# Projections by one level of Strassen, and bf16 column products for the memory's denominators

## The chip, the cores and the metric

The kernel runs on all eight cores of one Trainium2 chip. Each core works on its own two sequences and its own feed-forward group, with no exchange between cores. The metric is the device time of the slowest core in microseconds (us).

## The reference

For each core: x is 2 sequences x 2048 tokens x 1024 features in float32.

```python
n = layernorm(x)
q, k, v = n @ Wq.T, n @ Wk.T, n @ Wv.T          # 4 heads of 256
attn = softmax(where(causal, q k^T, min)) v
sq = elu(q) + 1
A_mem = (sq @ mem) / (sq @ z + 1e-6)             # mem 256x256, z 256x1 per head
g = sigmoid(betas)
x = x + (g * A_mem + (1 - g) * attn) @ Wo.T + bo
h1 = layernorm(x) @ W1[core].T + b1              # 1024 -> 4096, no nonlinearity
x = x + h1 @ W2[core].T + b2
```

The feed-forward part is linear, so the kernel first folds W2 W1 into one 1024x1024 matrix. Float32 operands of TensorE are split into a bf16 high and a bf16 low part, and a product is the three matmuls high-high, high-low and low-high.

## The kernel before

Four stages follow one another on every engine: setup (the fold), projections, attention, and a tail. Each engine runs its own program, written out by hand, and the programs meet only at semaphores. There is no planner. SP issues the loads in program order, POOL issues stores and makes sums, ACT evicts and casts the high parts, DVE subtracts the low parts, TensorE (PE) multiplies.

**Setup** (`setup_sync` to `setup_gpsimd`, lines 334 to 548) runs 64 steps: two column halves of W2 W1, 32 chunks each. A step is 24 matmuls into eight PSUM banks (L515). For each step SP loads 512 KB of w1 (L339) and 256 KB of w2 (L343), ACT casts both (L389, L391), DVE subtracts both (L433, L437) and adds the bias product (L451). Buffers are double. In between, every second step loads 512 KB of a projection weight into `wsin` (L365) and splits it into the resident regions `ra` and `rb` (L399, L475); Wo goes to DRAM. At step 34 SP issues `load_xt(e, 0)`, the eight loads of the first token block's transposed input (L303). Between the halves the banks are evicted and two statistics broadcasts are made (`stat_pe`, L284).

**Projections** (lines 595 to 815) loop over 8 blocks of 512 tokens, and in each over 24 output tiles of 128x512: 8 of q, 8 of k, 8 of v. A tile is 8 chunks x 3 matmuls of 128x128x512 (L765) into bank T % 4. ACT casts it (L632), DVE subtracts the low part (L682), POOL stores (L798, L805). For the q tiles ACT also takes the exponential (L637), and DVE and ACT make `elu + 1` and its split (L691, L694, L612, L653). `a_mem` (L724) multiplies it with the memory: 12 matmuls (L736), and one fp32 product (L743) of all-ones with `zb`, which DVE made from z (L701, L706). ACT copies this denominator (L619), DVE takes the reciprocal of 128x512 (L659) and multiplies (L665), and POOL stores (L787). Beside this the next block is normalised: `stat_tile` (L253), `ln_sub` (L222), `ln_hi`, `ln_lo`. The banks are given back by `bank_free` (L571). At the end SP loads head 0 into `ra`.

**Attention** (864 on) works through 8 heads; its scores (L1046) run some 20 tiles ahead of the value product (L1083). DVE subtracts the maximum (L997) and the low part of the probabilities (L1011), POOL sums them (L1124). PE also makes 128-column products of both types there, and one-column fp32 products (L1096). The **tail** does the output projection (L1317), layernorm and the folded product (L1337).

Of the kernel before, what the change touches and what calls it, by code (L numbers as in the profile page):

```python
# [7 lines left out]
BF16 = mybir.dt.bfloat16  # L8
# [18 lines left out]
def _build_nc():  # L27
# [31 lines left out]
    m_s = dram("m_s", [128, 2, NCH, D], dt=BF16)  # L59

# [77 lines left out]
    ld_xt = sem("ld_xt")  # L138
    dve_xc = sem("dve_xc")
    dve_ln = sem("dve_ln")  # L140
    act_lnh = sem("act_lnh")
    dve_lnl = sem("dve_lnl")
# [4 lines left out]
    dve_lo = sem("dve_lo")  # L147
    dve_e = sem("dve_e")
    dve_sq = sem("dve_sq")
    act_sqh = sem("act_sqh")  # L150
    dve_sql = sem("dve_sql")
    dve_t = sem("dve_t")
# [6 lines left out]
    st_am = [sem(f"st_am{i}") for i in range(4)]  # L159
# [47 lines left out]

    ea = ExitStack()
    ln0 = sb(ea, "ln0", 8192, BF16)
    memhl = sb(ea, "memhl", 4096, BF16)  # L210
    mB = [sb(ea, f"mB{i}", 512) for i in range(2)]
    rB = [sb(ea, f"rB{i}", 512) for i in range(2)]
    xT = sb(ea, "xT", 4096)
    xnat = sb(ea, "xnat", 1024)
    bst = sb(ea, "bst", 12)
    mv = [sb(ea, f"mv{i}", 8) for i in range(2)]
    sd1 = [sb(ea, f"sd1_{i}", 4) for i in range(2)]
    rs1 = [sb(ea, f"rs1_{i}", 4) for i in range(2)]

    def ln_sub(e, m, c, lnt):  # L222
        e.wait_ge(ld_xt, 128 * (m + 1))
        e.wait_ge(act_sb, 2 * (m + 1))
        e.tensor_tensor(xT[:, c * 512:c * 512 + 512],
                        xT[:, c * 512:c * 512 + 512], mB[m % 2][:],
                        op=OP.subtract).then_inc(dve_xc, 1)
        e.wait_ge(dve_xc, 8 * m + c + 1)
        e.tensor_tensor(xT[:, c * 512:c * 512 + 512],
                        xT[:, c * 512:c * 512 + 512], rB[m % 2][:],  # L230
                        op=OP.mult).then_inc(dve_ln, 1)

    def ln_hi(e, m, c, lnt):
        e.wait_ge(dve_ln, 8 * m + c + 1)
        if m >= 2:
# [1249 lines left out]
```

## Time and profile before

| | us |
|---|---|
| median of 3 runs | 3454.31 |
| lowest and highest of them | 3035.23, 3604.91 |
| profiled execution, own time | 3049.88 |
| its span, slowest core | 3048.3 |
| spans of the eight cores | 3021.1 to 3048.3 |
| PE busy | 2993.2 |
| DVE busy | 1748.6 |
| ACT busy | 1025.2 |
| POOL busy | 966.6 |
| setup, projections, attention, tail: start of each | 0, 390, 1510, 2350 |

The span is from the first instruction to the last on the slowest core. Busy times are of one engine; they overlap, and an engine that is not the bottleneck may rest at no cost. The starts of the stages are the first matmul of each stage, rounded.

### The profile page before, as it was taken

The numbers are of one execution on the slowest core, as the hardware profiler recorded it, in microseconds if no ns is written. First come the engines' busy times: TensorE is split into PE (matmuls) and PEld (weight loads), VectorE is DVE, ScalarE is ACT, GpSimd is POOL, SyncE is SP. The second block draws the span as 40 slices with busy tenths as digits, with TensorE's granted clock in tenths as the row PEclk, the third lists the DMA queues.
The fourth block names the chain that finished last, engine by engine and source line by source line (L and its number), as shares of the span: only waits on it lengthen the run. The fifth ranks groups of instructions, "written<-read, shape, count | busy, mean of one in ns | idle before, by whom it ended". The sixth has DMA issues, their size and how long they took to land.

```text
span 3048.3 us, 45116 instructions; the slowest of 8 cores (3021.1 to 3048.3 us)
## 1 busy us (share of the span) xinstructions
PE 2993.2 (98%) x14704; PEld 1454.3 (48%) x14704; DVE 1748.6 (57%) x2540; ACT 1025.2 (34%) x1861; POOL 966.6 (32%) x992
## 2 busy tenths in 40 slices
PE   8989999999999999999999999999998999999998
PEld 3444444444444444444455555555554444444443
DVE  5556664636364645535288888888887343323332
ACT  3334431222222221212166666666664111101110
POOL 0000022121212121121146667656767332223221
PEclk8899999999999999999999999999999999999999
DMA  7777833132323232212442333223324322222101
GB/s 209 200 222 198 239 110 113 65 109 70 107 69 108 71 109 80 90 59 67 155 141 70 108 101 133 76 90 119 117 93 127 99 83 77 77 80 76 52 18 49
DMA packets 102646, 322.91 MB, mean 106 GB/s; under 512 B 14864, under 2 KB 16144, under 8 KB 96016
## 3 DMA queue, kind: packets, MB, share of 16 engines
q1 hardware_dynamic: 73360, 227.73, 24.4%
q0 software_dynamic: 29056, 92.30, 8.9%
q8 instruction: 121, 1.98, 0.3%
q14 instruction: 109, 0.89, 0.1%
HBM read 210.93 MB, written 109.05 MB: 105 GB/s over the span
## 4 chain that ended last, share of the span: by engine, by line
PE 95%; DVE 1%; issue 1%; POOL 1%; DMA 0%; ACT 0%; SPq 0%; DVEq 0%; ACTq 0%; POOLq 0%
PE pb L765 33%; PE pb L1046 11%; PE pb L515 11%; PE pb L1083 11%; PE pb L1317 11%; PE pb L1337 11%; PE pb L736 3%; PE pb L1063 1%; PE pb L1105 1%; PE pb L743 1%; PE pb L1096 1%; POOL ssac L1390 1%; DVE pring L1011 1%; DMA w1f<-w 0%; PE pb L1026 0%
## 5 line engine op out<-in xcount | busy, mean ns | idle before, releaser
L765 PE MATMUL pb<-ln,ra 128*128 128x512 bf16 x2560 | 644.4, 380 | 0.0
L1124 POOL TENSOR_TENSOR psr<-psr,sring 128x512 f32<-128x512 f32 (+3 forms) x288 | 351.4, 1220 | 206.5 <-ACT sring L948 196.2
L682 DVE TENSOR_TENSOR qst<-pb,qst 128x512 bf16<-128x512 f32 x192 | 132.7, 691 | 484.9 <-ACT qst L632 336.7
L765 PEld LDWEIGHTS pb<-ln,ra 128*128 128x128 bf16 x2560 | 251.2, 98 | 310.9 <-issue 21.0
L515 PE MATMUL pb<-w2hl,w1hl 128*128 128x512 bf16 x1536 | 359.6, 401 | 21.1 <-DVE w2hl L437 20.4
L632 ACT CAST qst<-pb 128x512 bf16<-128x512 f32 x192 | 112.6, 586 | 687.6 <-PE pb L765 687.6
L765 PE MATMUL pb<-rb,ln 128*128 128x512 bf16 x1536 | 332.8, 379 | 0.0
L1011 DVE TENSOR_TENSOR pring<-sring,pring 128x512 bf16<-128x512 f32 (+1 forms) x320 | 319.9, 1000 | 0.0
L798 POOL DMA_DIRECT2D qk_s<-qst x128 | 88.1, 688 | 654.9 <-DVE qst L682 654.9
L1337 PE MATMUL pb<-ln,rb 128*128 128x512 bf16 x1344 | 293.5, 379 | 0.0
L515 PEld LDWEIGHTS pb<-w2hl,w1hl 128*128 128x128 bf16 x1536 | 156.2, 102 | 223.6 <-issue 103.7
L765 PEld LDWEIGHTS pb<-rb,ln 128*128 128x128 bf16 x1536 | 150.3, 98 | 181.2
L971 DVE TENSOR_TENSOR mxr<-pb,mxr 128x512 f32<-128x512 f32 (+3 forms) x288 | 171.5, 595 | 103.9 <-ACT sring L935 102.9
L935 ACT COPY sring<-pb 128x512 f32<-128x512 f32 (+1 forms) x320 | 166.8, 521 | 177.9 <-PE pb L1046 81.6
L1083 PE MATMUL pb<-pring,rb 128*128 128x512 bf16 (+2 forms) x960 | 204.7, 351 | 5.8 <-DVE pring L1011 4.9
L1337 PEld LDWEIGHTS pb<-ln,rb 128*128 128x128 bf16 x1344 | 131.5, 98 | 163.3 <-issue 8.0
L946 ACT ACTIVATE pring<-sring 128x512 bf16<-128x512 f32 (+1 forms) x320 | 182.2, 569 | 76.7 <-DVE sring L997 69.1
L1083 PE MATMUL pb<-pring,ra 128*128 128x512 bf16 (+2 forms) x960 | 204.8, 350 | 0.5 <-DVE pring L1011 0.5
L1046 PE MATMUL pb<-rb 128*128 128x512 bf16 (+2 forms) x960 | 205.1, 350 | 0.0
L1046 PE MATMUL pb<-ra 128*128 128x512 bf16 (+2 forms) x960 | 201.1, 349 | 0.2 <-DVE mxr L971 0.2
L765 PE MATMUL pb<-ln,rb 128*128 128x512 bf16 x512 | 194.0, 379 | 0.0
L997 DVE TENSOR_TENSOR sring<-sring,pb 128x512 f32<-128x512 f32 (+1 forms) x320 | 190.2, 594 | 0.0
(120 smaller groups left out, 3710.4 us busy)
## 6 DMA issues: line engine op xcount, KB each, us to landing
w1f<-w SPq DMA_DIRECT2D x64, 512.0 KB, 4.0
qk_s<-qst POOLq DMA_DIRECT2D x128, 256.0 KB, 2.5
w2f<-w2t SPq DMA_DIRECT2D x64, 256.0 KB, 4.4
xnat<-x SPq DMA_DIRECT2D x32, 512.0 KB, 4.3
xT<-xt SPq DMA_DIRECT2D x64, 256.0 KB, 8.1
am_s<-amb POOLq DMA_DIRECT2D x64, 256.0 KB, 4.0
v_s<-qst POOLq DMA_DIRECT2D x128, 128.0 KB, 2.4
ra<-qk_s SPq DMA_DIRECT2D x16, 1024.0 KB, 12.0
```

The lines of the kernel that those rows point to most:

```text
L515: inst = e.matmul(pb[it][:], a_, b_, start=(c == 0 and p == 0), stop=(c == NI - 1 and p == 2))
L765: inst = e.matmul(pb[T % 4][:], st_, mv_, start=(c == 0 and p == 0), stop=(c == NCH - 1 and p == 2))
L935: e.copy(sl(g, c0), pb[g % 3][:, c0:512]).then_inc(act_s, 1)
L946: e.activation(pl(g, 0, c0), sl(g, c0), AF.Exp).then_inc(act_ph, 1)
L971: e.tensor_tensor(mx[:, c0:512], pb[g % 3][:, c0:512], mx[:, c0:512], op=OP.max).then_inc(dve_mx, 1)
L997: e.tensor_tensor(sl(g, c0), sl(g, c0), pb[(3, 7)[n % 2]][:, c0:512], op=OP.subtract).then_inc(dve_sub, 1)
L1011: e.tensor_tensor(pl(g, 1, c0), sl(g, c0), pl(g, 0, c0), op=OP.subtract).then_inc(dve_pl, 1)
L1046: inst = e.matmul(pb[g % 3][:, c0:512], reg[:, ko:ko + 128], reg[:, qo + c0:qo + 512], start=(c == 0 and p == 0), stop=(c == 1 and p == 2 ...
L1083: inst = e.matmul(pb[4 + c][:, c0:512], reg[:, vo:vo + 128], pl(g, p % 2, c0), start=(i == 0 and p == 0), stop=(g == LAST[n] and p == 2))
L1124: e.tensor_tensor(ps[:, c0:512], ps[:, c0:512], sl(g, c0), op=OP.add).then_inc(pool_sum, 1)
L1317: inst = e.matmul(bank[:], ra[:, so:so + 128], reg[:, mo:mo + 512], start=(c == 0 and p == 0), stop=(c == NCH - 1 and p == 2))
L1337: inst = e.matmul(bank[:], rb[:, so:so + 128], ln_tile(n, p % 2, c), start=(c == 0 and p == 0), stop=(c == NCH - 1 and p == 2))
```

## The change

**Projections.** The eight blocks become four passes (`NP`) of two blocks (two blocks are the two column halves of the right-hand matrix, the two halves of the 1024 features are the inner split). One level of Strassen makes seven products instead of eight: a pass has 84 tiles, 7 products for each of 4 output groups of q, of k and of v, and a tile is 4 chunks x 3 = 12 matmuls. The operands of the products are sums of quarters, made on POOL, cast on ACT, and subtracted on DVE (`set_sum`, `set_hi`, `set_lo`), through a ring of four. Row sums of the next pass are made while the 28 value tiles run, one product ahead, into eight homes for seven sums. Weight sums are made once: the value ones and two groups in setup, six groups in pass 0; they are stored to DRAM and loaded again in passes 1 to 3, a group of 7 tiles ahead.

**Outputs.** ACT copies 4 of 7 products to SBUF parts, DVE adds or subtracts 8 times per 7 tiles from PSUM; four outputs are done at products 3 to 6. Their low parts are subtracted on POOL for q and k, on DVE for v. `elu` is now ReLU(-q), then Exp(-that) on ACT.

**Denominators.** z is split in bf16 (`zhl`). The product is 16 matmuls of one or two columns, DVE adds, adds 1e-6 and takes the reciprocal of 128x4, and four fp32 broadcasts spread it one tile later.

**Setup.** w1 has three buffers, the transposed input of two blocks is loaded one piece per step (24 to 39), four statistics broadcasts are made between the halves, row sums of the first pass stand in steps 58 to 63. Wo is split in pass 1. `ra` and `rb` are allocated after the projections and take the place of their buffers.

```diff
-        for n in range(NBLK):
-            for i in range(24):
...
+    NP = NBLK // 2
+    NTL = 84 * NP
+    PROD = (1, 2, 3, 6, 5, 4, 7)
+    COPIES = ((0, 3), (2,), (1,), (), (), (), ())
+    ADDS = ((), ((3, OP.subtract),), ((3, OP.add),), ((3, OP.add),),
+            ((1, OP.add), (0, OP.subtract)), ((2, OP.add), (0, OP.add)),
+            ((0, OP.add),))
...
+    def set_sum(e, st, i):
...
+        if v >= 4:
+            e.wait_ge(dve_cl, lo_of_sum[v - 4])
+        e.tensor_tensor(shaped(st, tmp[v % 4][:]), quarter(st, i, 0),
+                        quarter(st, i, 1), op=op).then_inc(pool_cs, 1)
...
+    def set_lo(e, st, i):
+        src = set_src(e, st, i)
+        e.wait_ge(act_ch, BASE[st] + i + 1)
+        e.tensor_tensor(shaped(st, target(st, i, 1)), src,
+                        shaped(st, target(st, i, 0)), op=OP.subtract
+                        ).then_inc(dve_cl, 1)
...
+    def items_at(n):
+        out = []
+        for st, first in ((("V", 0), 6), (("V", 1), 15), (("V", 2), 24),
+                          (("V", 3), 33), (("W", 0), 42), (("W", 1), 51)):
+            if first <= n < first + 7:
+                out.append((st, n - first))
+        for i in range(28):
+            if n == (58 + i // 5 if i < 25 else 63):
+                out.append((("X", 0), i))
+        return out
...
-            if n == 34:
-                load_xt(e, 0)
-        load_xt(e, 1)
+            if 24 <= n < 40:
+                load_xt(e, (n - 24) // 8, n % 8)
...
+    def bank_free(e, T):
...
+            k = tile_at(T - 4)[2]
+            if COPIES[k]:
+                e.wait_ge(act_c, CA[T - 4])
+            if ADDS[k]:
+                e.wait_ge(dve_c, CD[T - 4])
...
+    def mem_at(T):
...
+        if 7 <= q < 35 and q % 7 in (2, 5):
+            return 8 * p + 2 * (q // 7 - 1) + (q % 7) // 5
...
+    RAW_AT = (3, 3, 4, 4, 5, 5, 6)
+    def raw_items(T, lag):
+        out = []
+        for g in range(2, 8):
+            for k in range(7):
+                if T == 7 * (g - 1) + RAW_AT[k] + lag:
+                    out.append((("W", g), k))
+        return out
...
+    STAT_AT = (9, 11, 13, 15, 17, 19, 21, 23)
...
+            if p >= 1 and 7 <= q <= 42 and q % 7 == 0:
+                e.wait_ge(pe_qkv, T)
+                load_group(p, q // 7 + 1)
...
+            if p + 1 < NP:
+                if 4 <= q < 20:
+                    m = 2 * (p + 1) + (q - 4) // 8
+                    load_xt(e, m, (q - 4) % 8)
...
+                if q in STAT_AT[:7]:
+                    load_xn(e, 8 * (p + 1) + STAT_AT.index(q) + 1)
...
+            if q == 66 and p == NP - 1:
+                head_zero(e)
...
-            e.wait_ge(dve_t, 2 * a + 2)
-            e.matmul(pb[6][:], onesf[:], zb[h % 2][:], start=True,
-                     stop=True).then_inc(pe_am, 1)
+            for t in range(4):
+                for k in range(2):
+                    z = 4 * h + 2 * k
+                    e.matmul(pb[6][:, 2 * t:2 * t + 2],
+                             sqhl[2 * n + k][:, t * 128:t * 128 + 128],
+                             zhl[:, z:z + 2], start=(k == 0), stop=False)
+                    inst = e.matmul(
+                        pb[6][:, 2 * t:2 * t + 1],
+                        sqhl[2 * n + k][:, 512 + t * 128:640 + t * 128],
+                        zhl[:, z:z + 1], start=False, stop=(k == 1))
+            inst.then_inc(pe_am, 1)
...
+            for c in range(4):
+                for s_ in range(3):
...
+            a = mem_at(T - 1)
+            if a is not None:
+                e.wait_ge(dve_rz, a + 1)
+                for t in range(4):
+                    inst = e.matmul(pb[6][:, t * 128:t * 128 + 128],
+                                    dcz[:, 8 + t:9 + t].broadcast_to(
+                                        [128, 128]),
+                                    idnf[:], start=True, stop=True)
+                inst.then_inc(pe_rz, 1)
```

In a tile, DVE's program runs in this order: the denominator's three operations of the last tile's memory product, the memory output of the one before, the additions from PSUM, `elu`'s last operation of two tiles ago, v's low part, `set_lo`, the statistics tile or the two layernorm operations (tiles 36 to 51).

## Rows read from the trace of the kernel before

**Rows 1.** The head of the page: the span, and busy us (share) xinstructions.

```profile
span 3048.3 us, 45116 instructions; the slowest of 8 cores (3021.1 to 3048.3 us)
PE 2993.2 (98%) x14704; PEld 1454.3 (48%) x14704; DVE 1748.6 (57%) x2540; ACT 1025.2 (34%) x1861; POOL 966.6 (32%) x992
```

**Rows 2.** The chain of waits, shares of the span by line.

```profile
by line: PE pb L765 32.7%; PE pb L1046 11.3%; PE pb L515 11.3%; PE pb L1083 10.9%; PE pb L1317 10.6%; PE pb L1337 10.5%; PE pb L736 2.7%; PE pb L1063 1.0%; issue 1.0%; PE pb L1105 0.9%; PE pb L743 0.9%; PE pb L1096 0.8%; POOL ssac L1390 0.6
```

**Rows 3.** Windows of the span: late fold, projections, a piece of attention.

```profile
core 6: us, PE busy (x) PEld busy (x) DVE busy (x) ACT busy (x) POOL busy (x), PEclk, DMA share, GB/s
230.00:382.00 152.00, 152.00 (x696) 68.35 (x694) 100.49 (x123) 61.16 (x79) 4.83 (x7) 0.99 0.78 219
390.00:1510.00 1120.00, 1120.00 (x5172) 515.15 (x5173) 568.03 (x790) 258.53 (x440) 215.65 (x320) 1.00 0.28 90
...
1600.00:1700.00 100.00, 99.78 (x595) 57.41 (x594) 85.38 (x138) 64.22 (x133) 66.50 (x55) 0.99 0.33 106
```

**Rows 4.** A piece of the chain: start us, us, what.

```profile
459.89 82.88 PE pb L765 x384
```

**Rows 5.** Timeline of PE in the projections: start us, us, engine line op.

```profile
413.96 2.75 PE L736 MATMUL pb<-sqhl,memhl 128*128 128x512 bf16 x12
416.55 1.02 PE L743 MATMUL pb<-zb,onesf 128*128 128x512 f32 x2
417.41 5.34 PE L765 MATMUL pb<-ln,ra 128*128 128x512 bf16 x24
422.59 1.05 PE L284 MATMUL pb<-idnf,rs 128*128 128x128 f32 x8
```

**Rows 6.** Timeline of PE in attention, where its products are small.

```profile
1642.34 0.50 PE L1083 MATMUL pb<-pring,ra 128*128 128x128 bf16 x6
1642.67 1.00 PE L1096 MATMUL pb<-onesf,psr 128*128 128x1 f32 x8
1643.54 1.46 PE L1046 MATMUL pb<-rb 128*128 128x512 bf16 x6
```

**Rows 7.** Timeline of the fold's middle, all engines: in brackets the idle time ahead.

```profile
209.01 7.86 SPq L303 DMA_DIRECT2D xT<-xt  x8
...
226.74 1.04 ACT L389 CAST w1hl<-w1f 128x1024 bf16<-128x1024 f32 x1 [10.27 <-DMA w1f<-w]
...
229.86 4.40 PE L515 MATMUL pb<-w2hl,w1hl 128*128 128x512 bf16 x10 [8.93 <-DVE w2hl L437]
```

**Rows 8.** Groups of instructions by form: busy us, mean ns | idle before.

```profile
L1124 POOL TENSOR_TENSOR psr<-psr,sring 128x512 f32<-128x512 f32 x192 | 269.1, 1402 | 132.4 <-ACT sring L948 124.5 <-POOL psr L1124 0.9
L1011 DVE TENSOR_TENSOR pring<-sring,pring 128x512 bf16<-128x512 f32 x224 | 255.9, 1142 | 0.0
...
L997 DVE TENSOR_TENSOR sring<-sring,pb 128x512 f32<-128x512 f32 x224 | 151.0, 674 | 0.0
...
L659 DVE RECIPROCAL denb<-denb 128x512 f32<-128x512 f32 x32 | 107.1, 3347 | 9.2 <-ACT denb L619 9.2
...
L798 POOL DMA_DIRECT2D qk_s<-qst x128 | 88.1, 688 | 654.9 <-DVE qst L682 654.9
```

**Rows 9.** Timeline of DVE and POOL in attention.

```profile
1563.03 1.27 POOL L1124 TENSOR_TENSOR psr<-psr,sring 128x512 f32<-128x512 f32 x1 [1.45 <-ACT sring L948]
1563.24 1.60 DVE L1011 TENSOR_TENSOR pring<-sring,pring 128x512 bf16<-128x512 f32 x1
```

**Rows 10.** Timeline of DVE in one step late in the fold.

```profile
357.66 1.23 DVE L433 TENSOR_TENSOR w1hl<-w1f,w1hl 128x1024 bf16<-128x1024 f32 x1 [2.69 <-ACT w1hl L389]
...
358.80 0.68 DVE L437 TENSOR_TENSOR w2hl<-w2f,w2hl 128x512 bf16<-128x512 f32 x1
...
359.40 0.74 DVE L451 SCALAR_TENSOR_TENSOR bacc<-w2f,b1s,bacc 128x512 f32<-128x512 f32 x1
```

**Rows 11.** DMA: SP's queue (packets, MB, share), and one load's time to landing.

```profile
q1 hardware_dynamic: 73360, 227.73, 24.4%
...
xnat<-x SPq DMA_DIRECT2D x32, 512.0 KB, 4.3
```

More of the change, by code:

```diff
@@ L158, in _build_nc @@
     st_qkv = [sem(f"st_qkv{i}") for i in range(4)]
-    st_am = [sem(f"st_am{i}") for i in range(4)]
+    st_am = [sem(f"st_am{i}") for i in range(2)]
     ld_qk = [sem(f"ld_qk{i}") for i in range(2)]
@@ L218, in _build_nc, with tile_at @@
     rs1 = [sb(ea, f"rs1_{i}", 4) for i in range(2)]
[L222 to L223 removed]
+    wost = wraw[:, 1024:2048].bitcast(BF16)
+    def tile_at(T):
+        q = T % 84
+        if q < 56:
+            return q // 28, q // 7 % 4, q % 7
+        return 2, (q - 56) % 4, (q - 56) // 4
+    CA, CD = [], []
+    for T in range(NTL):
+        k = tile_at(T)[2]
+        CA.append((CA[-1] if CA else 0) + len(COPIES[k]))
+        CD.append((CD[-1] if CD else 0) + len(ADDS[k]))
@@ new lines, in _build_nc @@
+    SETS = ([("V", c) for c in range(4)] + [("W", 0), ("W", 1), ("X", 0)]
+            + [("W", g) for g in range(2, 8)]
+            + [("X", p) for p in range(1, NP)])
+    BASE, SBASE = {}, {}
+    lo_of_sum = []
+    tot = 0
+    for st_ in SETS:
+        BASE[st_], SBASE[st_] = tot, len(lo_of_sum)
+        tab, rep_ = (B_SUM, 4) if st_[0] == "X" else (A_SUM, 1)
+        for i in range(7 * rep_):
+            if tab[PROD[i // rep_]][1] is not None:
+                lo_of_sum.append(tot + 1)
+            tot += 1
@@ new lines, in end_of, with sum_no, quarter @@
+    def end_of(st):
+        return BASE[st] + (28 if st[0] == "X" else 7)
+    def sum_no(st, i):
+        tab, r = (B_SUM, 4) if st[0] == "X" else (A_SUM, 1)
+        if tab[PROD[i // r]][1] is None:
+            return None
+        return SBASE[st] + sum(tab[PROD[x // r]][1] is not None
+                               for x in range(i))
+    def quarter(st, i, side):
+        if st[0] == "X":
+            k, n = B_SUM[PROD[i // 4]][side]
+            o = (8 * n + 4 * k + i % 4) * 512
+            return xT[:, o:o + 512]
+        m, k = A_SUM[PROD[i]][side]
+        if st[0] == "V":
+            o = k * 1024 + m * 512
+            return wraw[:, o:o + 512]
+        return wraw[:].rearrange("p (k c m o) -> p k m c o", k=2, c=4,
+                                 m=2)[:, k, m]
@@ L1395, in _build_nc @@
     e4.close()
+    er.close()
     def on_sync(e):
```

862 lines of the change are left out of this document (550 added, 312 removed).

## The prediction

> **What bounds the kernel now.** I read the page's head first: PE is busy 2993.2 of 3048.3 us [rows 1]. The chain of waits by line then gives 32.7% of the span to the projections' matmuls (L765), 2.7% and 0.9% to the memory's products (L736, L743) and almost nothing to other engines [rows 2]. The windows by stage show where the others have room: in the projections (390 to 1510 us) PE never rests, DVE is busy 568 of 1120 us, ACT 259, POOL 216, DMA 0.28; in the fold ahead of them (230 to 382 us) DVE is at 100 of 152 us and DMA at 0.78 [rows 3]. So the projections cost what their matmuls cost, and a saving there counts in full as long as the extra work put on DVE, POOL and DMA stays behind PE.
>
> The PE rows give prices. A chain piece of 384 matmuls takes 82.88 us [rows 4]: 0.2158 us each. A memory product is 12 such matmuls, 2.59 us (413.96 to 416.55), then one fp32 product over 512 columns, 0.86 us to the next start; four fp32 broadcasts of 128 columns (L284) are recorded at 1.05 us against that product's 1.02, so I count them at 0.89 [rows 5].
>
> **The change on PE.** Before: 8 blocks x 24 tiles x 24 = 4608 matmuls. After: 4 passes x 84 tiles x 12 = 4032, seven products for eight. Removed: 576 x 0.2158 = 124.3 us.
>
> Added, in each of 32 memory products: 16 bf16 matmuls of one or two columns, each with its own 128-column weight load, and four fp32 broadcasts for one fp32 product over 512 columns (0.89 for 0.86 us, 1 us in all). No row shows a bf16 product of so few columns. The nearest are six bf16 products of 128 columns with their weight loads, 0.33 us or 0.055 us each, and eight fp32 passes of one column, 0.87 us or 0.109 us each [rows 6]. The fp32 passes load fp32 weights; these load bf16 ones, so I take 0.055: 512 x 0.055 = 28 us. Ends: 0 (if loads hid entirely) and 56 us. The Trainium skill (TensorE: Matmul & The Clock Gate, Back-to-back issue gap) gives a sustained 81 ns for a weight load with a 128-column matmul; our row says 55 ns. By the page's figure the term would be an estimated 41 us.
>
> PE alone: -124.3 + 28 + 1 = -95 us.
>
> **The fold's middle.** Before, eight loads of the transposed input go out in one burst at 209.0 us, the next weight cast waits 10.27 us for its DMA, and PE stands 8.93 us [rows 7]. The change sends one such load per step and gives the weights a third buffer. I take the 8.9 us as gone. Four statistics broadcasts instead of two now stand before bank 4 is reused, 2 x 0.89 us, partly in gaps that PE has there anyway: +1. Sum -8 us; ends -10 and +2 (new 1 MB raw loads queue ahead of the weights).
>
> **The fold's end: DVE against POOL.** This is the first place where the change costs. Row sums are now made on POOL (two SBUF operands), split by ACT, and subtracted on DVE (two SBUF operands). In the attention stage a DVE operation with both operands in SBUF (L1011) averages 1142 ns where one of the same size with a PSUM operand (L997) takes 674; POOL's own operation averages 1402 [rows 8]. The timeline tells why: POOL works from 1563.03 for 1.27 us, the DVE operation that starts at 1563.24 ends at 1564.84, that is, it waits for POOL and then takes its 0.6 to 0.7 us [rows 9]. The two take turns.
>
> 28 row-sum pieces of the first pass stand in steps 58 to 63. A step's fixed DVE work is 1.14 + 0.60 + 0.74 = 2.48 us (the starts 357.66, 358.80 and 359.40) [rows 10], all with two SBUF operands; a piece adds 0.60. Up to the weights of step 63: 5 x 2.48 + 1.74 + 25 x 0.60 = 29.1 us. POOL makes 17 to 20 sums by then, of which its ring of four lets 4 be done ahead: 13 to 16 x 1.27 = 16.5 to 20.3 us. Taken in turns that is 46 to 49 us. PE comes to step 63 at 6 x 5.18 = 31.1 us, and DVE starts 1.2 us into that: 29.9 us. So PE waits 16 to 19 us; I take 16. Ends: 0 if the turns are not strict, 22.
>
> **Pass 0 of the projections.** Until tile 49 the weights' sums are made here too. Per tile of 2.59 us in tiles 38 to 42: DVE has 10 layernorm and 7 split operations (17 x 0.60) and 6 additions from PSUM (6 x 0.60, which take no turn), POOL 5 sums and 4 splits (9 x 1.27). In turns 10.2 + 11.4 = 21.6 us against 13.0: DVE falls 8.6 us behind. Four PSUM banks let it be three tiles (7.8 us) late, so the first burst costs PE 1 us; two easier tiles give back 1.6, and the second burst (45 to 49) costs 7. In the query groups (26.9 us of PE: 7 x 2.59 + 2 x 4.36) POOL's 13 operations and 8 issues (688 ns, [rows 8]) fill 22 to 26 us: 1 us. Together 9 us, ends 0 and 22.
>
> **Passes 1 to 3.** The waits that are new sit on the broadcast (PE, behind DVE's three small operations, in the tile after each memory product) and on four-bank release by act_c and dve_c. Both have a tile or more in hand: behind DVE's broadcast wait stand only two to four operations of 0.6 us, within 4.36 + 2.59 - 0.9 us. The 32 reciprocals of 3.35 us (L659) are gone [rows 8]. In the value tiles 72 to 79 DVE has 8 x 4 x 0.60 us plus 6 turns of some 0.9 us, 24.6 for 20.7: 4 us late of 7.8, no stall.
>
> DMA: weights are now read from DRAM in passes 1 to 3. In a query group of 26.9 us: 1.8 MB of weights, 1.0 of stores, 1.0 of memory output, 1.8 + 1.7 of input for the next pass, 7.3 MB or 271 GB/s. The queue that moved 227.73 MB in 24.4% of the span did 306 GB/s while busy [rows 11]; the highest long window held 219 GB/s at 0.78 [rows 3]. SP issues these in order, and a statistics load (4.3 us, [rows 11]) waits behind the weight group, then DVE waits for it. By the landing times worked through tile by tile (a group of 1.8 MB is some 8 us, and has 18 to 27) it just fits: 4 us for both passes. In pass 3, 6 MB for head 0 (issued at tile 66) stand ahead of the last value product's weights (tile 76): within these 4. Ends: 0 and, at 219 GB/s, 7.3/0.219 - 26.9 = 6.4 us in 3 groups of 2 passes, 38 us.
>
> The attention and tail are untouched; only ra and rb lie elsewhere.
>
> **Sum.** -95 - 8 + 16 + 9 + 4 = -74 us. The profiled execution's own time is 3049.9 us (span 3048.3 plus 1.6), so 2976 us. It stands 0.5% above the lowest run, 3035.2, and well below the median of the three, 3454.3; I predict an execution like the profiled one, since nothing in the trace works at the median's pace. -74 us is -2.4%, close to the 2% (61 us, that is 2989 us) that a measurement of this kernel can about tell from no change.
>
> **Rivals.**
> *The engines keep up.* Turns cost nothing at the fold's end and in pass 0, DMA lands in time: 2976 - 16 - 9 - 4 = 2947 us. For it: in 1600 to 1700 us DVE was 85% and POOL 67% busy, and PE was busy for 99.78 of 100 us [rows 3]. Against it: [rows 9]. Chance 0.15.
> *DMA decides in the query groups.* At the fold's rate each of six groups is 6.4 us late: 2976 - 4 + 38 = 3010 us. For it: all eight cores read at once. Against it: the queue's 306 GB/s. Chance 0.2.
> *Small products pace at the fp32 row*, 0.109 us: 2976 + 28 = 3004 us. Against it: bf16 weights. Chance 0.07. By the page's 81 ns this would be an estimated 2989 us.
> *The broadcast wait: slower than before.* Each of 32 memory products has PE wait for DVE's reduce, add and reciprocal one tile later. If DVE, in order and behind a statistics tile whose load is late or behind turns, is over 5 us behind there, PE pays all beyond it, 32 times. It decides from 74/32 = 2.3 us each; at 4 us, 2976 + 128 = 3104 us. For it: the statistics tiles stand at odd tiles 9 to 23, among those products. Against it: DVE is at 17 of 27 us in these groups. Chance 0.13.
> Forecast: 0.45.
>
> **How the numbers follow.** The likeliest case has its own range, 2955 to 3000. With the first rival below, and DMA and the small products above, the 8 in 10 go from 2943 to 3040. Faster by over 2% (below 2989): 0.75 of the forecast, all of the first rival, a little of the DMA one: 0.53. Slower by over 2% (above 3111): the upper half of the broadcast rival and what I have not thought of: 0.11. Within: 0.36.
>
> **What would show it.** In the changed profile: 4032 matmuls of the projections at 0.216 us; the small products near 0.9 us per memory product; no 8.9 us hole in the fold's middle; PE idle of some 16 us in the last six steps of the fold, released by DVE's weight split; DVE splits longer than 680 ns where POOL sums run; pass 0 some 9 us longer than pass 3; PE idle in passes 1 and 2 under 5 us. Wrong would be: PE idle released by DVE's reciprocal in front of the broadcasts, waits for weight groups, or no idle at all at the fold's end.

## The result and the profile after

The changed kernel takes 3029.07 us (median of 20 runs) and the kernel before 3040.26 us, measured again beside it. The ratio is 0.9963 [0.9953, 0.9972]: 11 us faster, 0.4%, which the interval separates from none and the 2% bound does not. The forecast was -74 us. Some medians here and below are raised by executions in which one die ran at a lower clock (the 3454.31 us at the top is one); the ratios leave them out, which leaves x9 and x11 one time each and x12 two.

The head of the page of the changed kernel, slowest core 3, answers to [rows 1]:

```profile
span 3027.7 us, 49575 instructions; the slowest of 8 cores (2990.4 to 3027.7 us)
...
PE 2898.9 (96%) x14832; PEld 1429.0 (47%) x14832; DVE 1904.9 (63%) x2778; ACT 1214.7 (40%) x2225; POOL 1397.4 (46%) x1344
```

PE's busy time fell from 2993.2 to 2898.9 us, by 94, and the time in which it rests rose from 55 to 129 us. In the chain of waits (answering to [rows 2]) PE has 79% now, and the rest is spread over every other engine.

```profile
PE 79%; DVE 6%; DMA 5%; issue 4%; POOL 3%; ACT 2%; DVEq 0%; ACTq 0%; SPq 0%; POOLq 0%
```

The windows of core 3 (answering to [rows 3]): late fold, projections, then pass 0, pass 1 and pass 2 alone.

```profile
core 3: us, PE busy (x) PEld busy (x) DVE busy (x) ACT busy (x) POOL busy (x), PEclk, DMA share, GB/s
230.00:382.00 152.00, 134.66 (x617) 60.28 (x616) 127.97 (x147) 63.22 (x98) 56.46 (x38) 0.98 0.56 177
390.00:1510.00 1120.00, 1049.29 (x5351) 500.14 (x5350) 693.81 (x997) 449.57 (x785) 555.30 (x600) 0.97 0.54 180
404.00:722.00 318.00, 271.93 (x1332) 127.72 (x1329) 222.69 (x298) 131.04 (x233) 175.99 (x179) 0.94 0.53 172
722.00:994.00 272.00, 259.94 (x1326) 123.88 (x1325) 183.06 (x262) 115.72 (x197) 136.60 (x149) 0.97 0.62 205
994.00:1260.00 266.00, 256.03 (x1321) 122.72 (x1318) 172.20 (x253) 109.07 (x190) 135.06 (x149) 0.99 0.52 171
```

**Where the time went.** I compare core 3 with core 3, since the profile before is of core 6, whose fold ran partly at a lower clock (a mean granted clock of 0.92 up to 390 us, core 3's 0.98 up to 368 us).

| core 3, us | before | forecast | after |
|---|---|---|---|
| projections start | 368.1 | 376 | 374.3 |
| their length | 1119.4 | 1037 | 1108.4 |
| attention and tail | 1541.0 | 1541 | 1545.0 |

The fold's sum came out near the forecast; the projections missed by 71 us (core 4: 58; over all cores they take 1086 to 1109 us, 1098.5 in the mean). Attention and tail are the same work before and after, and their times go with the granted clock: 1545 us at a mean of 0.98 on core 3 of the changed kernel, 1525 us at 1.00 on its core 4. A pass has 84 x 2.59 us of tiles, 8 x 2.59 us of memory products, their small products and broadcasts (8 x 1.3) and four statistics broadcasts, 252.2 us of matmul work at full rate. The windows show 318, 272 and 266 us: PE idle 46, 12 and 10, and another 20, 8 and 4 in which it is busy and yet does less, which is where the granted clock is 0.94, 0.97 and 0.99. The last piece, from pass 3's first memory product on, has no work for a next pass, and is 225 us in every run: 223 of work.

The cores also lie further apart than before, and the metric is the slowest of eight. Over the times that the ratio counts, the slowest core of the changed kernel spans 3026.4 us in the mean and the average core 3008.6, 18 us less; in the kernel before, as measured beside the experiments, the two are 4 to 8 us apart, and in x1 to x8 below 9 to 13. So some 5 to 10 us of what is missing is this spread, whose cause is not shown.

The waits of PE from 400 to 1483 us (waits, total us, times, longest):

```profile
engine line waited for: us in total, times, longest us
PE pb L1105 <- POOL sqr L1214: 19.7, 14, 6.5
PE pb L1105 <- DVE amb L1033: 15.3, 3, 5.4
PE pb L1163 <- DVE dcz L1024: 13.9, 5, 6.7
PE pb L469 <- ACT xqf L479: 6.7, 2, 4.6
PE pb L1152 <- DVE eb L1050: 5.6, 2, 2.9
```

PE is idle 70.4 us there, and half of it, 35.0 us, stands at the memory product (L1105), for its input or its bank. The next are the broadcast (L1163) and the statistics (L469): PE stops wherever it takes something that DVE, POOL or ACT makes with little in hand. One such place, timeline of all engines:

```profile
428.58 1.16 POOL L1185 TENSOR_TENSOR qst<-cs,qst 128x512 bf16<-128x512 f32 x1 [2.94 <-ACT qst L971]
429.07 1.21 DVE L1061 SCALAR_TENSOR_TENSOR sqf<-cs,eb 128x512 f32<-128x512 f32 x1
430.90 2.37 POOL L1214 TENSOR_TENSOR sqr<-sqf,sqr 128x512 bf16<-128x512 f32 x2
432.27 1.55 DVE L1061 SCALAR_TENSOR_TENSOR sqf<-cs,eb 128x512 f32<-128x512 f32 x1 [0.67 <-POOL sqr L1214]
432.42 4.30 PE L1105 MATMUL pb<-sqr,memhl 128*128 128x512 bf16 x12 [2.74 <-POOL sqr L1214]
434.38 0.15 PEld L1105 LDWEIGHTS pb<-sqr,memhl 128*128 128x128 bf16 x1 [0.28 <-issue]
434.80 0.15 PEld L1105 LDWEIGHTS pb<-sqr,memhl 128*128 128x128 bf16 x1 [0.27 <-issue]
```

Two things are to be seen. POOL's last row for the memory product ends at 433.27 and DVE's operation, begun at 432.27, only at 433.82: the turns of [rows 9], now in the projections. And after PE's wait of 2.74 us the 12 matmuls take 4.30 us, not 2.75 [rows 5]: the weight loads follow at 0.42 us, where 0.2158 is the full rate, so the clock is at 1.2 and not 2.4 GHz. The sum is in the groups of PE over the projections: L1152's two forms have 896.9 us where 4032 x 0.2158 is 870.1, and L1105 99.1 where 384 x 0.2158 is 82.9.

```profile
L1152 PE MATMUL pb<-xqf,wq 128*128 128x512 bf16 x2688 | 606.2, 384 | 14.8 <-DVE eb L1050 5.6 <-ACT cs L959 4.1 <-DVE wq L378 3.4
L1152 PE MATMUL pb<-wq,xqf 128*128 128x512 bf16 x1344 | 290.7, 379 | 0.0
L1105 PE MATMUL pb<-sqr,memhl 128*128 128x512 bf16 x384 | 99.1, 413 | 35.0 <-POOL sqr L1214 19.7 <-DVE amb L1033 15.3
```

A second such place begins with a load. SP issues the 1 MB raw load at 472.43 and the statistics load behind it at 473.59; both land some 12 us later. POOL and DVE wait for them, and PE then waits 6.71 us for DVE's three small operations, which are queued behind the statistics (the broadcasts too take 2.05 us, not 1.05):

```profile
472.43 0.39 SPq L394 DMA_DIRECT2D wraw<-wkt  x1
473.59 0.33 SPq L436 DMA_DIRECT2D xnat<-x  x1
...
484.17 2.49 POOL L359 TENSOR_TENSOR tmp<-wraw 128x512 f32<-128x512 f32 x2 [6.63 <-DMA wraw<-wkt]
485.52 1.29 DVE L444 BATCH_NORM_STATS2 bst<-xnat 128x6 f32<-128x512 f32 x2 [9.44 <-DMA xnat<-x]
...
487.89 0.18 DVE L1024 RECIPROCAL dcz<-dcz 128x4 f32<-128x4 f32 x1 [0.30 <-DVE dcz L1021]
...
488.22 2.05 PE L1163 MATMUL pb<-idnf,dcz 128*128 128x128 f32 x8 [6.71 <-DVE dcz L1024]
```

The groups of pass 0 by form (404 to 722 us), DVE and POOL:

```profile
L359 POOL TENSOR_TENSOR tmp<-wraw 128x512 f32<-128x512 f32 x30 | 40.0, 1341 | 25.1 <-DMA wraw<-wkt 17.9 <-DMA wraw<-wqt 7.3
L378 DVE TENSOR_TENSOR wq<-tmp,wq 128x512 bf16<-128x512 f32 x30 | 27.6, 933 | 8.2 <-ACT wq L373 8.2
...
L378 DVE TENSOR_TENSOR wq<-wraw,wq 128x512 bf16<-128x512 f32 x12 | 14.9, 1245 | 0.0
```

DVE's two-operand form takes 933 to 1245 ns against 0.68 us alone; POOL waits 25 us for raw weights and then works its backlog off. How full the two were in the query groups, windows from the first memory product to the third, the fifth and the seventh (columns as above):

```profile
400.90:432.40 31.50, 26.29 (x156) 13.14 (x157) 27.21 (x39) 16.24 (x30) 19.26 (x20) 1.00 0.59 171
432.40:474.10 41.70, 31.30 (x157) 14.72 (x158) 25.97 (x42) 18.77 (x32) 21.54 (x22) 0.88 0.71 209
474.10:517.70 43.60, 30.43 (x164) 15.49 (x165) 21.22 (x35) 18.87 (x32) 21.32 (x22) 0.86 0.38 127
```

Each window holds 26.9 us of PE's work. DVE is busy 27.2, 26.0 and 21.2 us in them and POOL 19.3 to 21.5: DVE alone was about as full as PE in the first two, with the time that it stands in turns counted in, and POOL had a fifth or more of the 26.9 us to spare. In the fold's end the same turns, timeline of core 3:

```profile
341.60 5.10 DVE L378 TENSOR_TENSOR xqf<-tmp,xqf 128x512 bf16<-128x512 f32 x3
342.76 7.26 POOL L359 TENSOR_TENSOR tmp<-xT 128x512 f32<-128x512 f32 x4
...
346.62 2.28 DVE L613 TENSOR_TENSOR w1hl<-w1f,w1hl 128x1024 bf16<-128x1024 f32 x1
...
348.82 1.75 DVE L617 TENSOR_TENSOR w2hl<-w2f,w2hl 128x512 bf16<-128x512 f32 x1
...
350.71 1.87 PE L686 MATMUL pb<-w2hl,w1hl 128*128 128x512 bf16 x4 [7.51 <-DVE w2hl L617]
```

PE waits there 2.56, 7.51 and 3.73 us, 13.8 in all. The hole of the fold's middle [rows 7] is gone. So is a wait that the forecast did not know, at the fold's end of the kernel before (core 3; 2.3 to 5.3 us by core):

```profile
364.70 3.54 PE L525 MATMUL pb<-onesf,bacc 128*128 128x1 f32 x16 [5.27 <-DVE mst L426]
```

And seven short waits are new earlier in the fold, 6.2 us in all on core 3. Last, the small products of one memory product (timeline of PE):

```profile
403.52 0.17 PE L1115 MATMUL pb<-zhl,sqr 128*128 128x2 bf16 x1
403.55 0.16 PE L1118 MATMUL pb<-zhl,sqr 128*128 128x1 bf16 x1
...
403.93 2.75 PE L1152 MATMUL pb<-xqf,wq 128*128 128x512 bf16 x12
```

Sixteen of them start within 0.41 us, one each 26 ns.

### The profile page after: what moved, and what is told of

Read it like the earlier page. It is cut to its first block, busy times and chain, and to the rows that moved or that the text cites. A ratio compares the mean times of both kernels' runs of the same rounds, so it can differ in the third digit from the quotient of the medians.

```text
span 3027.7 us, 49575 instructions; the slowest of 8 cores (2990.4 to 3027.7 us)
## 1 busy us (share of the span) xinstructions
PE 2898.9 (96%) x14832; PEld 1429.0 (47%) x14832; DVE 1904.9 (63%) x2778; ACT 1214.7 (40%) x2225; POOL 1397.4 (46%) x1344
## 4 chain that ended last, share of the span: by engine, by line
PE 79%; DVE 6%; DMA 5%; issue 4%; POOL 3%; ACT 2%; DVEq 0%; ACTq 0%; SPq 0%; POOLq 0%
PE pb L1152 22%; PE pb L1468 11%; PE pb L1739 11%; PE pb L1759 11%; PE pb L1505 10%; PE pb L686 7%; PE pb L1105 2%; DMA xnat<-x 2%; DMA w2f<-w2t 1%; PE pb L1485 1%; DVE pring L1433 1%; POOL tmp L359 1%; DVE wq L378 1%; PE pb L1527 1%; PE pb L1163 1%
## 5 line engine op out<-in xcount | busy, mean ns | idle before, releaser
L1152 PE MATMUL pb<-xqf,wq 128*128 128x512 bf16 x2688 | 606.2, 384 | 14.8 <-DVE eb L1050 5.6
L1152 PEld LDWEIGHTS pb<-xqf,wq 128*128 128x128 bf16 x2688 | 263.4, 99 | 326.5 <-issue 40.5
L686 PE MATMUL pb<-w2hl,w1hl 128*128 128x512 bf16 x1536 | 337.6, 382 | 30.7 <-DVE w2hl L617 29.7
L1050 DVE TENSOR_TENSOR cs<-cs,pb 128x512 f32<-128x512 f32 x280 | 186.0, 683 | 188.2 <-PE pb L1152 111.6
L1759 PE MATMUL pb<-ln,rb 128*128 128x512 bf16 x1344 | 293.5, 379 | 0.0
L1185 POOL TENSOR_TENSOR qst<-cs,qst 128x512 bf16<-128x512 f32 x128 | 157.3, 1229 | 291.8 <-ACT qst L971 291.8
L1152 PE MATMUL pb<-wq,xqf 128*128 128x512 bf16 x1344 | 290.7, 379 | 0.0
L1152 PEld LDWEIGHTS pb<-wq,xqf 128*128 128x128 bf16 x1344 | 131.5, 98 | 158.6
L1682 DVE SCALAR_TENSOR_TENSOR outb<-pb,beT,x 128x512 f32<-128x512 f32 x64 | 47.9, 749 | 232.9 <-PE pb L1759 232.9
L1645 ACT ACTIVATE sqt<-xc 128x512 f32<-128x512 f32 x64 | 40.1, 631 | 357.0 <-DVE xc L1692 323.4
```

The source lines that it names most:

```text
L686: inst = e.matmul(pb[it][:], a_, b_, start=(c == 0 and p == 0), stop=(c == NI - 1 and p == 2))
L1050: e.tensor_tensor(part(T, r), part(T, r), pb[T % 4][:], op=op).then_inc(dve_c, 1)
L1152: inst = e.matmul(pb[T % 4][:], st_, mv_, start=(c == 0 and s_ == 0), stop=(c == 3 and s_ == 2))
L1759: inst = e.matmul(bank[:], rb[:, so:so + 128], ln_tile(n, p % 2, c), start=(c == 0 and p == 0), stop=(c == NCH - 1 and p == 2))
```

## The experiments

The theory after this reading: PE's lost time in the projections comes from pass 0's weight sums, first of all (POOL's own time, the turns it forces on DVE, the raw loads), and the half clock adds to it. The rivals: the statistics loads, which stand behind big loads; the weight groups of passes 1 to 3. Pass times below are read from first memory product to first memory product on cores 3 / 4, and in the last column as the mean of all eight cores, always of one execution. The experiments ran on three chips, on which the kernel before takes about 3020 to 3027 us and not 3040; each ratio is to the kernel before run beside it on the same chip.

| kernel | ratio to before | projections start | pass 0 | pass 1 | pass 2 | passes 0 / 1 / 2, mean of eight |
|---|---|---|---|---|---|---|
| changed | 0.9963 [0.9953, 0.9972] | 374 / 377 | 318 / 311 | 272 / 266 | 267 / 266 | 313 / 268 / 265 |
| x1 | 0.9958 [0.9942, 0.9974] | 376 / 378 | 307 / 314 | 262 / 268 | 260 / 263 | 309 / 265 / 260 |
| x2 | 0.9919 [0.9900, 0.9939] | 385 / 375 | 298 / 299 | 266 / 266 | 266 / 265 | 297 / 266 / 265 |
| x3 | 0.9863 [0.9834, 0.9892] | 376 / 376 | 276 / 275 | 265 / 263 | 266 / 266 | 280 / 266 / 265 |
| x4 | 0.9947 [0.9926, 0.9967] | 381 / 382 | 315 / 313 | 261 / 264 | 259 / 259 | 312 / 262 / 259 |
| x5 | 0.9954 [0.9936, 0.9972] | 378 / 377 | 299 / 295 | 266 / 270 | 263 / 266 | 302 / 269 / 265 |
| x6 | 0.9949 [0.9930, 0.9969] | 377 / 372 | 300 / 302 | 268 / 265 | 263 / 267 | 303 / 267 / 265 |
| x7 | 0.9937 [0.9916, 0.9959] | 378 / 383 | 302 / 304 | 261 / 264 | 259 / 261 | 305 / 265 / 260 |
| x8 | 0.9941 [0.9916, 0.9966] | 360 / 359 | 316 / 318 | 272 / 265 | 266 / 269 | 314 / 269 / 266 |
| x9 | 2979.5 us, one time | 380 / 383 | 278 / 280 | 266 / 267 | 263 / 268 | 278 / 267 / 263 |
| x10 | 0.9885 [0.9862, 0.9907] | 382 / 384 | 296 / 292 | 264 / 270 | 259 / 259 | 290 / 264 / 259 |
| x11 | 2989.1 us, one time | 377 / 376 | 309 / 310 | 261 / 260 | 257 / 257 | 307 / 260 / 258 |
| x12 | none, see there | 372 / 377 | 292 / 292 | 269 / 267 | 258 / 263 | 290 / 265 / 259 |

A pass's own matmul work is 252 us. The pass times of the eight cores of one kernel scatter with a standard deviation of 1 to 5 us, which leaves some 2 us of doubt on a mean of eight and more on two cores; where the two cores and the mean differ, the mean is the better reading.

**x1: a second statistics buffer**, loaded one slot earlier.

```diff
-        e.dma_start(out=xnat[:], in_=x_r[k]).then_inc(ld_xn, 16)
+        e.dma_start(out=xn_of(k)[:], in_=x_r[k]).then_inc(
+            ld_xn if k < 8 else ld_xq[k % 2], 16)
```

> Changed kernel, with a second buffer for the statistics tile's 512 KB load from token tile 8 on; its load is issued one statistics tile (two product tiles) earlier. In the changed kernel the landing of these loads (10 to 12 us in pass 0, where a 1 MB raw weight load stands ahead of it) holds DVE, then the denominator's operations and the memory output, then PE. Theory L (late landings, DVE in order, the clock falls after each wait): pass 0 from 318 us to some 290, passes 1 and 2 from 272 and 267 to some 255 each, 45 us less in all. Theory T (DVE and POOL taking turns in SBUF sets pass 0): under 10 us less, nothing in pass 0. Theory R (the raw weight loads themselves, which POOL and ACT wait for in order): passes 1 and 2 as under L, pass 0 unchanged, 20 us less.

Of DVE's waits in pass 0 those for the statistics load go (17.1 us before). Core 3 gains 11, 10 and 6 us in the passes, core 4 nothing (+4, +2, -3), and the interval lies on that of the changed kernel. In the mean of eight cores the passes lose 4, 3 and 5 us, 12 in all for the 45 of the theory of late landings. The waits are real, but taking them away gives little back; that what stands behind them is late for another reason too is the likely reading, not a shown one.

**x2: no raw weight loads for groups 3 to 7.** The sums read what lies in the buffer.

```diff
-            if p == 0 and q in (14, 21, 28, 35, 42):
-                load_raw(e, ("W", q // 7 + 1))
```

> Changed kernel without the raw weight loads of groups 3 to 7 (1 MB each, in pass 0): the sums are made again of group 2's raw weights, so that k and part of q are computed from wrong weights; every operation of the engines stays. Theory R: pass 0 loses most of its 66 us above what its PE work needs (252 us), some 45 us less in all, passes 1 and 2 unchanged. Theory L: this also takes 1 MB from in front of four of the eight statistics loads, 20 to 30 us less. Theory T: under 5 us less.

Pass 0 loses 20 / 12 us (mean 16), the others nothing much: less than either theory of the loads expected (45, and 20 to 30), more than that of the turns (under 5). Both the wait for the raw pieces and the delay of what stands behind them on SP's queue are in this.

**x3: no sums of the weights on POOL in pass 0.** ACT and DVE take the first quarter itself, so these products are of unsummed weights; loads, casts, splits and stores all stay.

```diff
+    def no_sum(st, k):
+        if st[0] == "W" and st[1] >= 2:
+            return True
+        return (B_SUM if st[0] == "X" else A_SUM)[PROD[k]][1] is None
```

> Changed kernel without POOL's sums for weight groups 2 to 7 in pass 0 (30 operations of 1.25 to 1.5 us): ACT and DVE split one raw quarter in place of the sum, so that the outputs are wrong; loads, splits and stores stay. Theory T: the turns are what pass 0 costs, 25 to 40 us less in pass 0. Theory L or R: POOL no longer waits for the raw loads but ACT and DVE still do, under 12 us less.

Pass 0 loses 42 / 36 us (mean 34), the most by far, and the kernel 1% more than the change gave. That is the size that the theory of the turns expected (25 to 40), but x5 below shows the turns to be the smaller part of it. The raw loads and the late statistics are still there. The 34 us and the 16 of x2 are not two separate costs: x9 below shows the wait for the raw loads to cost nothing once the sums are gone, so part of the 34 is probably the sums coming late because of the loads. No run leaves out both.

**x4: no weight group loads in passes 1 to 3**; the products use pass 0's last weights.

```diff
-            if p >= 1 and 7 <= q <= 42 and q % 7 == 0:
-                e.wait_ge(pe_qkv, T)
-                load_group(p, q // 7 + 1)
```

(The loads of groups 0 and 1 and TensorE's waits for all of them go too.)

> Changed kernel without the loads of the q and k weight groups in passes 1 to 3 (24 of 1.8 MB): PE multiplies what lies in the two halves, so that q and k of these passes are wrong. Pass 0 keeps its 318 us under every theory. Theory L: the statistics loads land in some 5 us, passes 1 and 2 fall from 272 and 267 us to some 256, 25 us less. Theory T, or waits that come from the order of the engines alone: passes 1 and 2 keep their times, under 4 us less.

Passes 1 and 2 lose 12 and 8 us on core 3, 2 and 7 on core 4, pass 0 nothing; they come to 259 to 264, not to the 256 of the theory of late landings. Of the rival that priced DMA at 38 us, 9 to 20 are there (12 in the mean of eight).

**x5: POOL writes constants where it made the weight sums.** Two memsets of 0.59 us each read no SBUF; the wait for the raw load stays, and the weights are constants.

```diff
+        if st[0] == "W" and st[1] >= 2:
...
+            e.memset(scr[0][:], 1.0).then_inc(pool_scr, 1)
+            e.memset(tmp[v % 4][:], 1.0).then_inc(pool_cs, 1)
+            return
```

> Changed kernel in which POOL fills the sum of weight groups 2 to 7 (30 sums of pass 0) with two memsets of 128x512 in place of the two-operand addition: POOL is about as long at work and still waits for the raw weights, but reads nothing in SBUF; these weights are then wrong. Theory T1 (turns: DVE's two-operand operations wait for POOL's): pass 0 falls from 311 to 318 us towards the 275 us that it had without these sums. Theory T2 (POOL's own time: its program is too long for the query groups, and the memory product waits for its last split): pass 0 keeps over 300 us. A mixture is read from where between them it lands.

Groups of pass 0, core 3:

```profile
L392 DVE TENSOR_TENSOR wq<-tmp,wq 128x512 bf16<-128x512 f32 x30 | 24.0, 813 | 10.5 <-ACT wq L387 10.5
...
L368 POOL MEMSET tmp<- 128x512 f32 x30 | 17.7, 590 | 0.0
...
L392 DVE TENSOR_TENSOR wq<-wraw,wq 128x512 bf16<-128x512 f32 x12 | 9.2, 762 | 0.0
```

DVE's splits fell from 27.6 to 24.0 and from 14.9 to 9.2 us, and all of DVE's busy time in pass 0 of core 3 from 222.6 to 209.9 us, as in x3 (209.3): the turns with these sums are gone. POOL is almost as busy with them as before (35.4 for 40.0 us). Pass 0 lost 19 / 16 us, but 11 us in the mean of eight, where x3 took 34 off. So the turns are about a third of the sums' cost. The Trainium skill (SBUF — State Buffer, SBUF: two separate sides) calls this pair of ports an exclusive lock between a DVE operation with two SBUF inputs and a GpSimd operation that reads SBUF; the memset reads none and DVE's rows got shorter beside it, as that rule has it.

**x9: x3, but POOL still waits for every raw load**. It parts POOL's waiting from its work.

```diff
+            if st[0] == "W" and A_SUM[PROD[i]][1] is not None:
+                raw_ready(e, st)
```

> As x3_nosum (no sums for weight groups 2 to 7 in pass 0), but POOL still waits for the raw weights at the place of each sum, in its program order. x3_nosum left pass 0 at 275 us, x5_memset (POOL waits and works, takes no turns) at 295 to 310. If POOL's wait in order is what holds the memory product's operands and the stores: pass 0 near 290 to 300 us. If it is POOL's own time of work: pass 0 stays near 275 us.

Pass 0 is 278 / 280 us, 2 / 5 us over x3, and 2 us under it in the mean of eight. POOL's waits as such cost next to nothing. What x5 leaves over x9, 22 / 16 us (mean 24), comes with POOL's own time: 35 us more work, which stands in its program ahead of the splits that the memory products wait for (L1214). In x5, ACT and DVE also wait for what POOL wrote, and in x9 they do not; no run parts the two.

**x6: the same work, at other tiles**: raw loads two tiles earlier, sums in tiles 1 to 4 of seven and not 3 to 6. Nothing is left out.

```diff
-    RAW_AT = (3, 3, 4, 4, 5, 5, 6)
+    RAW_AT = (1, 2, 2, 3, 3, 3, 4)
...
-            if p == 0 and q in (14, 21, 28, 35, 42):
-                load_raw(e, ("W", q // 7 + 1))
+            if p == 0 and q in (12, 19, 26, 33, 40):
+                load_raw(e, ("W", q // 7 + 2))
```

> Changed kernel, computing the same: the seven pieces of each weight group 2 to 7 stand in tiles 1, 2, 2, 3, 3, 3, 4 of the group ahead in place of 3, 3, 4, 4, 5, 5, 6, where the four finished outputs give POOL, ACT and DVE their own work; the raw load moves with them. If the bursts of work on POOL and DVE are what pass 0 pays (T1 or T2): 10 to 25 us less in pass 0, passes 1 to 3 unchanged. If the total of the work or the landing of the raw loads sets it: within 5 us.

Pass 0 loses 18 / 9 us (mean 10), within the 10 to 25 expected of bursts: when the same work is asked for matters.

**x7: x6 with the second buffer of x1.** Complete as well.

> Changed kernel, computing the same, with both: the spread pieces of the run before and the second statistics buffer. If the two causes are separate, the savings add: 20 to 35 us less than the changed kernel, that is near 3000 us. If one wait only takes the other's place: no better than the better of the two alone.

Pass 0 stays at x6's 302 / 304; passes 1 and 2 come to 259 to 264. The two mend different places, and together they are some 8 us better than the change (0.0026 of 3020), with intervals that overlap by a little: less than the 20 to 35 us expected.

**x8: no row sums on POOL for the first pass**, whose inner products are of unsummed inputs: the fold's end alone.

```diff
+        if st == ("X", 0):
+            return True
```

> Changed kernel without POOL's 20 row sums for the first pass (steps 58 to 63 of the fold): ACT and DVE split one quarter in place of each sum, so the first pass multiplies wrong rows. The prediction's turns: the fold's end loses its idle time of 2.6, 7.5 and 3.7 us and the half-rate matmuls behind them, 14 to 18 us less, the start of the projections moves from 374 to 382 us (by core) to some 360. If DVE's own work of 28 pieces sets it: under 5 us less.

The projections start at 360 / 359 us, 15 and 18 earlier (14 to 18 expected), and pass 0 is unchanged. PE's timeline where the three waits were:

```profile
325.73 32.32 PE L690 MATMUL pb<-w2hl,w1hl 128*128 128x512 bf16 x149
```

**x10: all of it, complete.** x7's buffer; DVE makes the sums of groups 2 to 7 itself (two of its own operations never take turns), one tile before the cast; the first pass's row sums too, over steps 54 to 63, and the fold's weight sets every 8 steps.

```diff
+            for st, i in raw_items(T, 0):
+                set_sum(e, st, i)
...
-            if n in (5, 14, 23, 32):
...
+            if n in (5, 13, 21, 29):
```

> Changed kernel, computing the same, with four edits: the second statistics buffer; DVE makes the sums of weight groups 2 to 7 (0.6 us of the shared access each, where POOL holds it for 1.27) and POOL none in pass 0; these pieces stand in tiles 0 to 4 of the group ahead, with the raw load right behind; in the fold the weight sets follow every 8 steps in place of 9, the first pass's 28 row pieces take steps 54 to 63 in place of 58 to 63, and DVE makes their sums. If turns and POOL's waits are the cause: the fold's end loses 10 to 14 of its 16 us, pass 0 comes to some 280 us, passes 1 and 2 to 262; 45 to 55 us less than the changed kernel, near 2975 us. If DVE itself becomes the bound in pass 0: pass 0 stays over 300 us and the whole gains under 25 us.

A ratio of 0.9885, with an interval clear of the changed kernel's, and pass 0 at 296 / 292 (mean 290): some 24 us off the changed kernel by the ratios, where 45 to 55, and pass 0 at 280, were expected. The pieces stand at other tiles than in x7 too, so what of the gain over x7 is DVE's making of the sums is not shown. The fold gained nothing. Its last steps wait 0.67 us at most, and new waits stand between 200 and 290 us, the longest at 238 us:

```profile
229.77 4.92 POOL L360 TENSOR_TENSOR tmp<-wraw 128x512 f32<-128x512 f32 x4 [6.02 <-DMA wraw<-wqt]
236.88 0.62 ACT L594 CAST w2hl<-w2f 128x512 bf16<-128x512 f32 x1 [8.85 <-DMA w2f<-w2t]
237.60 0.69 DVE L630 TENSOR_TENSOR w2hl<-w2f,w2hl 128x512 bf16<-128x512 f32 x1 [8.24 <-ACT w2hl L594]
...
238.44 4.00 PE L707 MATMUL pb<-w2hl,w1hl 128*128 128x512 bf16 x9 [6.36 <-DVE w2hl L630]
```

PE waits there for the split of a small load that is late (w2f); that the raw loads at closer spacing hold it back on SP's queue is the likely cause, which x12 tests.

**x11: x1 and x4 together**: what do passes 1 and 2 cost without late loads?

> Changed kernel with the second statistics buffer and without the q and k weight groups' loads in passes 1 to 3 (q and k of these passes are wrong). Passes 1 and 2 need 252 us of PE work and take 266 to 272; either edit alone left 259 to 264. If late landings are all of it: 254 us or less each. If a part comes from the engines' order (the value stores' ring at the pass's start, DVE's queue at the broadcasts): they stay at 258 to 260.

260 and 257 us: 5 to 9 us over their work still. About half of what passes 1 and 2 lose goes with these loads (16 of 29 us in the mean of eight). The rest stays at the 258 to 260 expected of the engines' own order, but nothing was taken out to show it.

**x12: x10 with the fold as the change had it**, sets moved by 1 and 2 steps only, row sums over steps 56 to 63.

```diff
-                          (("V", 3), 33), (("W", 0), 42), (("W", 1), 51)):
+                          (("V", 3), 33), (("W", 0), 41), (("W", 1), 49)):
...
-            if n == (58 + i // 5 if i < 25 else 63):
+            if n == 56 + 2 * i // 7:
```

> The kernel before this one (both statistics buffers, row sums of groups 2 to 7 made on VectorE) took the stall away from the fold's last eighth, but asked for the fold's raw loads and sets at closer spacing, and VectorE's waits in front of w2hl came up in four earlier places instead (4.0, 3.1, 2.7 and 6.4 us), each while a w2f piece was still landing: its projections began at 373 to 383 us, no earlier than the changed kernel's. Here the same work is spread: sets at steps 6, 15, 24, 33, 41 and 49, raw loads a step or so ahead of them, the first pass's row sums on VectorE over steps 56 to 69. If the fold loses time by how densely raw loads sit on the queue beside w2f, the projections begin by 370 us or earlier, 6 to 10 us ahead of the kernel before this one, pass 0 stays at 283 to 296 us, and the median is near 2985 us, a ratio near 0.986. The rival, that VectorE's added sums fill the fold wherever they stand, expects the same 373 to 383 us, with the waits moved again and the ratio at 0.988 or above.

The projections start at 372 / 377 us, 10 / 7 earlier than in x10 (9 in the mean of eight), though not by 370 (the row sums stand in steps 56 to 63, not 69). That bears out the spacing of the loads, with part of the row sums moved as well. Its two times are 2976.6 and 2984.7 us, beside 3018.9 to 3023.4 for four of the kernel before: 1.4% by their means (2980.6 / 3021.5 = 0.9865). There is no interval, so that it beats x10 is likely and not shown; that it is faster than the kernel before is plain, within the 2% all the same. Windows of its core 3, pass 0 to pass 2:

```profile
398.00:690.00 292.00, 264.23 (x1328) 125.55 (x1328) 230.09 (x326) 132.50 (x232) 137.44 (x149) 0.96 0.58 185
690.00:959.00 269.00, 258.27 (x1329) 123.35 (x1330) 183.09 (x262) 115.60 (x197) 136.83 (x149) 0.98 0.66 208
959.00:1217.00 258.00, 253.43 (x1330) 122.54 (x1331) 174.43 (x255) 108.85 (x191) 136.18 (x149) 1.00 0.54 177
```

## Why the prediction was wrong

It forecast 2976 us, faster by more than 2%; measured is 0.4%. By its own steps:

- **What bounds the kernel.** Right for before: a saving on PE would count in full if the rest stayed behind PE. The rest did not.
- **The change on PE, -95.** The 576 matmuls are gone at their price (-124.3). The small products took 13 us, not 28: the row it was priced by (0.055 us, products of 128 columns) is twice too dear for one or two columns. The rival *small products pace at the fp32 row* falls. That PE's busy time fell by 94.3 us, almost the forecast, is a coincidence: it holds the half rate too, and two cores.
- **The fold's middle, -8**, and **its end, +16.** Both right: the hole is gone; the waits are 13.8 us on <-DVE w2hl, named ahead, and x8 gives 15 and 18. That their sum fits as well, the start of the projections moved by +6 to +9 for a forecast +8, has luck in it: the old wait at the fold's end went (5.27 us on core 3) and short new ones came (6.2 us), and neither was in the sum.
- **Pass 0, +9: the step that failed.** Measured 66 / 59 us over its work, 61 in the mean of eight, beyond its upper end of 22. The term that it had wrong is that of the query groups, passed over with "1 us": of the 46 us that PE is idle on core 3, seven waits between 420 and 518 us, the query tiles, hold 29. The turns were in the forecast, but their price was taken only where it had DVE fullest (tiles 38 to 49). For the query groups it had DVE at 17 of 27 us, and DVE was busy 21 to 27; it had POOL at 22 to 26 of 26.9 us and called that a fit, and POOL was busy only 19 to 22. So it is not fullness that makes POOL late: it finishes the memory product's input when its program comes to it, behind raw pieces that land up to 12 us after issue, behind DVE and ACT, and behind its own sums. x3 puts 34 us (36 to 42 on cores 3 and 4) on the sums, x5 about a third of that on turns, and x9 leaves the rest to POOL's own time and the waits for its sums, and none to its waits for loads alone.
- **A term not in the sum: the clock.** After most of its longer waits PE ran at 1.2 GHz for a while. By the groups above that is 27 + 16 us, which still counts the ends of matmuls that lie beside other rows; the balance, 1108.4 - 70.4 idle - 1005 of work, is 33 us. Some 3 of them are a stretch of 15 us at a granted clock of 0.81 (from 871 us) with no wait ahead of it. So one microsecond of waiting cost about 1.4.
- **Passes 1 to 3, +4.** Measured 20 and 14 us for passes 1 and 2 on core 3 (14 each on core 4; 16 and 13 in the mean of eight), pass 3 nothing. That is a second term too small. It had the landings fit tile by tile; x4 and x11 give the loads about half of what was lost.
- **The rivals.** *DMA decides in the query groups* named a real cost, at 9 to 20 us in passes 1 and 2 where it said 38, and the smaller one; the raw loads of pass 0, which it did not price, have part in another 16 (x2). *The broadcast wait* occurs five times of 32 (13.9 us), behind a late statistics load as written, but not each time. *The engines keep up* fell. None of them had pass 0's query groups late by POOL's and DVE's own order; the rivals lacked what happened.
- **The range** 2943 to 3040 held the median; the chance of 0.36 for no change that can be told was too low for a forecast 0.4% beyond the bound whose failures all lay on one side.

Open stays what the last 23 us of pass 0 in x3 (28 in the mean of eight) go back to; on its core 3 PE is idle 18 of them, 9.0 in four waits at the broadcast for DVE. Open too is why the cores of one kernel differ by up to 23 us in the projections.

## What to carry to other kernels

When a change takes work off the bounding engine and gives it to others in a stage, sum each program in order, at the points where the bounding engine takes something from it; the fullness of a stretch says nothing of the lateness at one place. Prepared operands that are read by everyone later (sums, splits) belong where their time and their turns cost least (x10 put them on DVE, among other things), and a small load that someone waits for should not stand behind megabytes with one buffer. Price PE's idle time with the slower matmuls that follow it.

## What the hardware showed that I had not expected

- A bf16 product of one or two columns with its own 128-column weight load starts every 26 ns (16 in 0.41 us), less than half of the 55 ns at 128 columns. The Trainium skill (TensorE: Matmul & The Clock Gate, Wait — 56ns, not 53.3ns?) has start-to-start never under some 25 ns; the trace agrees at 26.
- After waits of 2.7 to 6.7 us PE's matmuls ran at half rate: 12 in 4.30 us for 2.75, and the broadcasts 2.05 us for 1.05, at a granted clock of 0.94 over pass 0. Not after each wait: behind one of 2.45 us (at 420.8 us) 36 matmuls took 7.93 us, the full rate.
- A POOL memset of 128x512 float32 takes 590 ns where its sum of two takes 1341 beside DVE, and leaves DVE's two-operand operations shorter (762 for 1245 ns in one form).
- A 0.5 MB load of 4.3 us [rows 11] lands after 12 us where a 1 MB load is issued 1.2 us ahead of it on the same queue.
